# Splitting expert weights one stage earlier, and giving VectorE's small steps a PSUM operand

### What does this kernel compute?

```python
x = x + xattn(layernorm(x), ctx, ctx, mask, Wq, Wk, Wv, Wo)          # 16 heads, 56 x 1500 scores a head
x = x + ffn(layernorm(x), ...)
# inside ffn, for its input x (called z in the kernel once the attention is added):
h = rmsnorm(x) * ln1_w;  x = x + causal_self_attention(rope(h @ wq), rope(h @ wk), h @ wv) @ wo
h = rmsnorm(x) * ln2_w
probs = softmax(h @ router_w);  topv, topi = top_k(probs, 2);  topv = topv / sum(topv)
weights = sum(one_hot(topi, 8) * topv)
act = silu(h @ w_gate[e]) * (h @ w_up[e]) * weights[e]
return x + sum_e act @ w_down[e]
```

### What does the change do?

- Loads: the first duo's up weights are requested as soon as all scores are masked, ahead of the waits for the last batch's values, normalised rows and the transposes before it; the down weights and the second duo keep those waits.
- Splits of duos 0 and 1: all six parts are placed in the last batch's step (ScalarE at units 4, 5, 11, 13, 16, 18, GpSimd in the same order), where before the second duo's three parts stood in expert steps 0 to 2. GpSimd clears `moeT` after its low part of step 1 and no longer before step 0.
- The scaling of rows by the inverse root mean square goes from VectorE (two units, or one expert step) to ScalarE.
- The Newton steps keep their variance and scratch values in PSUM columns. The last pair's roots, done in one stretch at expert step 0, are spread over steps 1, 2, 2 and 3.
- Routing: logits less their maximum stay in PSUM; ScalarE writes the exponential twice, to SBUF and in place in PSUM. Each comparison reads one operand from PSUM, results go to PSUM, and the ranks are split over two units or steps (`ranks`, `sum_ranks`). Some unit numbers move by one.

```diff
-TURN_ATT_AT, WEIGH_AT = (14, 16), 18
-TAKE_AO_AT = 19
+TURN_ATT_AT, WEIGH_AT = (13, 15), 17
+TAKE_AO_AT = 18
-ROOTS_0, SCALE_0, TURN_0, LOGITS_0, EXP_0, RANK_0, PICK_0, TURN_GATES_0 = (0, 1, 2, 4), (5, 6), 8, 12, 15, 16, 18, 20
-SPLIT_0 = (4, 5, 13)
+ROOTS_0, SCALE_0, TURN_0, LOGITS_0, EXP_0, RANK_0, PICK_0, TURN_GATES_0 = (0, 1, 2, 4), 6, 8, 11, 13, (14, 15), 16, 19
+SPLIT_0 = {(0, 0): 4, (0, 1): 5, (0, 2): 11, (1, 0): 13, (1, 1): 16, (1, 2): 18}
+ROOTS_L = (1, 2, 2, 3)
-ROOTS_1, TURN_1, LOGITS_1, EXP_1, RANK_1, PICK_1, TURN_GATES_1 = (20, 21, 22), 24, 26, 27, 28, 29, 30
+ROOTS_1, SCALE_1, TURN_1, LOGITS_1, EXP_1, RANK_1, PICK_1, TURN_GATES_1 = (20, 21, 22), 22, 24, 26, 27, (27, 28), 29, 30
...
             sp.wait_ge(s_masked, CHUNKS * B)
+            load_up(0)
             sp.dma_start(rank_tri[:], t["rank_tri"]).then_inc(s_mixed, 16)
...
             sp.wait_ge(s_pT, UNITS * (B - 1))
-            for e in range(2):
-                load_duo(e)
+            load_down(0)
+            load_up(1)
+            load_down(1)
...
+            def scale_rows(c):                       # on ScalarE
+                act.wait_ge(s_root, c + 1)
+                act.wait_ge(s_z, HPAIRS * (c + 1))
+                if c:
+                    act.wait_ge(s_h2, 1)
+                for i in range(HPAIRS):
+                    nc.scalar.mul(z2[:, i, :], z[:, HPAIRS * c + i, :],
+                                  nrm[:, 3, HPAIRS * c + i:HPAIRS * c + i + 1]).then_inc(s_zn2, 1)
...
-                part = gates[0:ROWS, HPAIRS * c:HPAIRS * (c + 1), :]
+                part = routes[c][0][0:ROWS, 0:HPAIRS * E].rearrange("p (t e) -> p t e", e=E)
+                nc.scalar.activation(gates[0:ROWS, HPAIRS * c:HPAIRS * (c + 1), :], part, ACT.Exp).then_inc(s_lexp, 1)
                 nc.scalar.activation(part, part, ACT.Exp).then_inc(s_lexp, 1)
...
+            def refine(v, y, a, done):
+                then(nc.vector.tensor_tensor(a, v, y, ALU.mult))
+                then(nc.vector.scalar_tensor_tensor(out=a, in0=a, scalar=-0.5, in1=y, op0=ALU.mult, op1=ALU.mult))
+                ins = nc.vector.scalar_tensor_tensor(out=y, in0=a, scalar=1.5, in1=y, op0=ALU.add, op1=ALU.mult)
...
+            def normal_rows(i, part):                # on VectorE, for the last pair
+                v, a = (misc[1][:, 448 + 4 * k:450 + 4 * k] for k in range(2))
...
             low_normal(0)                            # on GpSimd
             split_expert(0, 2)
-            pool.wait_ge(s_y, PAIRS)
-            nc.gpsimd.memset(moeT[:], 0.0).then_inc(s_moe_set, 1)
+            for k in range(3):
+                split_expert(1, k)
             for n in range(STEPS):
-                if n in (0, 1, 2):
-                    split_expert(1, n)
                 low(n)
+                if n == 1:
+                    pool.wait_ge(s_y, PAIRS)
+                    nc.gpsimd.memset(moeT[:], 0.0).then_inc(s_moe_set, 1)
```

More of the change, by code:

```diff
@@ L69 @@
 STATS_AT, NORM_AT, TURN_ROWS_AT, QK_AT, ROPE_AT, ROT_AT = 8, (10, 11, 13), 15, 18, 19, 20
-VALUES_AT, KEYS_AT, ATTEND_AT, TURN_ATT_AT, WEIGH_AT = 2, (2, 5), (9, 11), (14, 16), 18
-TAKE_AO_AT, TURN_OUT_AT, OUT_AT = 19, 21, 23
+VALUES_AT, KEYS_AT, ATTEND_AT, TURN_ATT_AT, WEIGH_AT = 2, (2, 5), (9, 11), (13, 15), 17
+TAKE_AO_AT, TURN_OUT_AT, OUT_AT = 18, 21, 23
 SETUP_AT = 8
-ROOTS_0, SCALE_0, TURN_0, LOGITS_0, EXP_0, RANK_0, PICK_0, TURN_GATES_0 = (0, 1, 2, 4), (5, 6), 8, 12, 15, 16, 18, 20
-SPLIT_0 = (4, 5, 13)
-PROJECT_L, TURN_ROWS_L, QK_L, VALUES_L, ATTEND_L, EXP_L, TURN_ATT_L = 0, 4, 5, 6, (10, 11), 12, (13, 14)
+ROOTS_0, SCALE_0, TURN_0, LOGITS_0, EXP_0, RANK_0, PICK_0, TURN_GATES_0 = (0, 1, 2, 4), 6, 8, 11, 13, (14, 15), 16, 19
+SPLIT_0 = {(0, 0): 4, (0, 1): 5, (0, 2): 11, (1, 0): 13, (1, 1): 16, (1, 2): 18}
+PROJECT_L, ROOTS_L, TURN_ROWS_L, QK_L, VALUES_L, ATTEND_L, EXP_L, TURN_ATT_L = 0, (1, 2, 2, 3), 4, 5, 6, (10, 11), 12, (13, 14)
 WEIGH_L, TURN_OUT_L, OUT_L = 16, 18, 19
-ROOTS_1, TURN_1, LOGITS_1, EXP_1, RANK_1, PICK_1, TURN_GATES_1 = (20, 21, 22), 24, 26, 27, 28, 29, 30
+ROOTS_1, SCALE_1, TURN_1, LOGITS_1, EXP_1, RANK_1, PICK_1, TURN_GATES_1 = (20, 21, 22), 22, 24, 26, 27, (27, 28), 29, 30
 SPREAD_1 = 31
@@ L82 @@
 TURN_BACK, ADD_BACK = 41, 42
-SPLIT_1 = {(1, 0): 0, (1, 1): 1, (1, 2): 2, (2, 0): 6, (2, 1): 7, (2, 2): 8, (3, 0): 13, (3, 1): 14, (3, 2): 15}
+SPLIT_1 = {(2, 0): 6, (2, 1): 7, (2, 2): 8, (3, 0): 13, (3, 1): 14, (3, 2): 15}
 HH = HA // 2
@@ L178, in xattn_ffn_kernel @@
         gates = kept("gates", [128, PAIRS, E])
-        gate_max, gate_sum = kept("gate_max", [128, HPAIRS]), kept("gate_sum", [128, HPAIRS])
-        above, same = kept("above", [128, HPAIRS, E, E]), kept("same", [128, HPAIRS, E, E])
-        rank = kept("rank", [128, HPAIRS, E])
+        gate_sum, rank = kept("gate_sum", [128, HPAIRS]), kept("rank", [128, HPAIRS, E])
+        same = kept("same", [128, HPAIRS, E, E])
         h_hi, h_lo = kept("h_hi", [D, PAIRS * 128], F32R), kept("h_lo", [D, PAIRS * 128], F32R)
@@ L225, in xattn_ffn_kernel @@
         banks = scores + outT
+        routes = ((scores[1], scores[0]), misc)
         s_x = sem("s_x")
@@ L261, in xattn_ffn_kernel @@
         s_zn2, s_h2, s_h_hi, s_h_lo = sem("s_zn2"), sem("s_h2"), sem("s_h_hi"), sem("s_h_lo")
-        s_h2_sb = sem("s_h2_sb")
+        s_h2_sb, s_root = sem("s_h2_sb"), sem("s_root")
         s_logits, s_lmax, s_lexp, s_gates = sem("s_logits"), sem("s_lmax"), sem("s_lexp"), sem("s_gates")
@@ L350, in _, with load_up, load_down @@
                         load_mask(TILES * (b + 1) + RAW_MASKS + 1 + k)
-            def load_duo(e):
+            def load_up(e):
                 sp.dma_start(up_raw[e][:], t["w_up"][e]).then_inc(s_up_raw[e], 16)
+            def load_down(e):
                 sp.dma_start(down_raw[e][:], t["w_down"][e]).then_inc(s_down_raw[e], 16)
             sp.wait_ge(s_masked, CHUNKS * B)
+            load_up(0)
             sp.dma_start(rank_tri[:], t["rank_tri"]).then_inc(s_mixed, 16)
@@ L362, in _ @@
             sp.wait_ge(s_pT, UNITS * (B - 1))
-            for e in range(2):
-                load_duo(e)
+            load_down(0)
+            load_up(1)
+            load_down(1)
             sp.wait_ge(s_y, PAIRS)
             for e in range(2, DUOS):
-                load_duo(e)
+                load_up(e)
+                load_down(e)
             for c in range(2):
@@ L591, in turn_normal @@
                     pe.wait_ge(s_zn2, HPAIRS * c + i + 1)
-                    mm = nc.tensor.transpose((scores[0], misc[1])[c][:, 128 * i:128 * (i + 1)], z2[:, i, :], ident[:])
+                    mm = nc.tensor.transpose(routes[c][1][:, 128 * i:128 * (i + 1)], z2[:, i, :], ident[:])
                 mm.then_inc(s_h2, 1)
@@ L598, in route @@
                 for i in range(HPAIRS):
-                    mm = nc.tensor.matmul((scores[1], misc[0])[c][0:ROWS, E * i:E * i + E], hT[:, 128 * i:128 * i + ROWS],
+                    mm = nc.tensor.matmul(routes[c][0][0:ROWS, E * i:E * i + E], hT[:, 128 * i:128 * i + ROWS],
                                           router[:], start=True, stop=True)
@@ L889, in step @@
                     if last:
-                        for k in range(3):
-                            if u == SPLIT_0[k]:
-                                split_expert(0, k)
+                        for (e, k), at in SPLIT_0.items():
+                            if at == u:
+                                split_expert(e, k)
+                        if u == SCALE_0:
+                            scale_rows(0)
                         if u == TURN_0 + 1:
@@ L976, in last_pair @@
                     take_aoT(i)
+                if n == SCALE_1:
+                    scale_rows(1)
                 if n == TURN_1:
@@ L1129, in squares @@
                     .then_inc(s_square, 1)
+            def refine(v, y, a, done):
+                then(nc.vector.tensor_tensor(a, v, y, ALU.mult))
+                then(nc.vector.scalar_tensor_tensor(out=a, in0=a, scalar=-0.5, in1=y, op0=ALU.mult, op1=ALU.mult))
+                ins = nc.vector.scalar_tensor_tensor(out=y, in0=a, scalar=1.5, in1=y, op0=ALU.add, op1=ALU.mult)
+                if done is None:
+                    then(ins)
+                else:
+                    ins.then_inc(done, 1)
             def second_norm(c, part):
+                v, a = (routes[c][0][:, 448 + 4 * k:448 + 4 * k + HPAIRS] for k in range(2))
                 pairs = slice(HPAIRS * c, HPAIRS * (c + 1))
-                v, y, a = (w[:, pairs] for w in (mean_sq, inv_rms, nrm[:, 0, :]))
+                y = inv_rms[:, pairs]
                 if part == 0:
                     dve.wait_ge(s_square, HPAIRS * (c + 1))
-                    then(nc.vector.tensor_scalar(v, v, 1.0 / D, RMS_EPS, ALU.mult, ALU.add))
+                    then(nc.vector.tensor_scalar(v, mean_sq[:, pairs], 1.0 / D, RMS_EPS, ALU.mult, ALU.add))
                     rsqrt_seed(v, y, a)
                 else:
[L1140 to L1148, removed]
```

(70 more changed lines are left out.)

### Where does the old version spend its time?

One profiled execution on the slowest core, in us unless ns is written; L12 is line 12 of the kernel. 1 busy time (PEld: TensorE's weight loads), 2 busy tenths in 40 slices (PEclk: granted clock), 3 DMA queues, 4 the chain that ended last, 5 costly groups with the idle time before them and its releaser, 6 DMA issues.

```text
span 932.9 us, 14973 instructions
## 1 busy us (share of the span) xinstructions
PE 880.3 (94%) x5072; PEld 755.4 (81%) x5072; DVE 636.8 (68%) x1738; ACT 560.8 (60%) x1093; POOL 592.6 (64%) x524
## 2 busy tenths in 40 slices
PE   5899999999999999999999999999999879799797
PEld 5579888978897889788878897889788758678696
DVE  5866776776667667766776677667766756657554
ACT  3648675756575657565756575657565636655453
POOL 1956685857585758575857585758575632746454
PEclk9999999999999999999999999999999979899899
DMA  6331222221222121212121212121211121100000
GB/s 207 101 124 58 67 67 67 59 67 59 66 59 67 59 67 59 67 59 67 58 67 58 67 59 67 59 67 59 67 26 50 31 113 59 60 1 1 1 11 10
DMA packets 26693, 56.86 MB, mean 61 GB/s; under 512 B 3458, under 2 KB 20650, under 8 KB 26618
## 3 DMA queue, kind: packets, MB, share of 16 engines
q1 hardware_dynamic: 26618, 55.92, 18.8%
HBM read 55.45 MB, written 0.46 MB: 60 GB/s over the span
## 4 chain that ended last, share of the span: by engine, by line
PE 79%; DVE 7%; POOL 5%; ACT 4%; issue 3%; DMA 1%; SPq 0%; POOLq 0%; DVEq 0%; ACTq 0%
PE pT L433 15%; PE outT L448 7%; PE outT L450 7%; PE outT L449 7%; PE scores L420 7%; PE scores L422 7%; PE scores L421 7%; PE misc L405 3%; PE misc L460 3%; POOL bias_rows L1503 2%; PE misc L531 2%; POOL p_rows L1510 1%; DVE p_rows L1096 1%; PE misc L550 1%; DVE p_lo L1114 1%
## 5 line engine op out<-in xcount | busy, mean ns | idle before, releaser
L1114 DVE TENSOR_TENSOR p_lo<-pT,p_hi 125x512 fp32r<-125x512 f32 (+1 forms) x384 | 238.3, 621 | 202.3 <-ACT p_hi L799 200.6
L799 ACT CAST p_hi<-pT 125x512 fp32r<-125x512 f32 (+1 forms) x384 | 202.8, 535 | 247.6 <-PE pT L433 247.3
L1503 POOL TENSOR_SCALAR bias_rows<-raw_mask 128x1500 bf16<-128x1500 uint8 x112 | 161.7, 1443 | 188.8 <-DVE min_part L1096 173.4
L433 PEld LDWEIGHTS pT<-ident,p_rows 128*125 128x125 f32 x1344 | 195.4, 189 | 39.8 <-DVE p_lo L1114 17.2
L1096 DVE CUSTOM_DVE_ANT_0 p_rows<-scores,bias_rows 128x500 f32<-128x500 f32 x336 | 224.6, 669 | 3.7 <-PE scores L422 2.7
L433 PE MATMUL pT<-ident,p_rows 128*125 128x128 f32 x1344 | 216.6, 277 | 9.8 <-DVE p_lo L1114 9.7
L790 ACT ACTIVATE p_rows<-p_rows,min_all 128x1500 f32<-128x1500 f32 x112 | 174.1, 1555 | 22.2 <-DVE min_all L1104 22.2
L1510 POOL TENSOR_SCALAR p_rows<-p_rows,inv 128x1500 f32<-128x1500 f32 x112 | 171.9, 1536 | 23.4 <-DVE inv L1109 16.0
L420 PE MATMUL scores<-kT_hi,q_hi 128*128 128x500 f32 x336 | 158.8, 473 | 3.1 <-DVE min_part L1096 1.5
L448 PE MATMUL outT<-p_hi,v_hi 125*128 125x512 f32 (+1 forms) x384 | 148.2, 386 | 0.0
L450 PE MATMUL outT<-p_hi,v_lo 125*128 125x512 f32 (+1 forms) x384 | 141.0, 367 | 0.0
(11 more groups left out here) (194 smaller groups left out, 1270.6 us busy)
## 6 DMA issues: line engine op xcount, KB each, us to landing
raw_mask<-in_mask SPq DMA_DIRECT2D x112, 187.5 KB, 2.4
raw_kT<-in_ctxT SPq DMA_DIRECT2D x16, 750.0 KB, 4.2
raw_v<-in_ctx SPq DMA_DIRECT2D x16, 750.0 KB
up_raw<-in_w_up SPq DMA_DIRECT2D x4, 896.0 KB, 5.8
down_raw<-in_w_down SPq DMA_DIRECT2D x4, 448.0 KB, 6.5
w_q<-in_wqT SPq DMA_DIRECT2D x2, 256.0 KB, 4.4
w_k<-in_wkT SPq DMA_DIRECT2D x2, 256.0 KB, 5.1
w_vo<-in_wvT SPq DMA_DIRECT2D x1, 512.0 KB, 3.8
```

The lines of the kernel that those rows point to most:

```text
L433: mm = nc.tensor.transpose(pT[n % 2][0:KT, i * TR:(i + 1) * TR], p_rows[slot][:, j * KT:(j + 1) * KT], ident[:])
L799: nc.scalar.copy(p_hi[n % NP][:, 0:cols], pT[n % 2][0:KT, 0:cols]).then_inc(s_p_hi, 1)
L1114: nc.vector.tensor_tensor(p_lo[n % NP][:, 0:cols], pT[n % 2][0:KT, 0:cols], p_hi[n % NP][:, 0:cols], ALU.subtract).then_inc(s_p_lo, 1)
L1503: nc.gpsimd.tensor_scalar(bias_rows[n % MASKS][:], raw_mask[n % RAW_MASKS][:], -BIG, BIG, ALU.mult, ALU.add) \
```

### What were the times without the change?

| what | value |
|---|---|
| median of three timed runs | 934.08 us |
| the profiled execution, its own time | 935.35 us |
| the profiled execution, its span | 932.9 us |
| mean granted clock of TensorE over the span | 0.985 |
| busy: TensorE / VectorE / ScalarE / GpSimd | 880.3 / 636.8 / 560.8 / 592.6 us |
| last batch's step (without scores of a next batch) | about 739 to 785 us |
| expert steps | about 785 to 929 us |
| TensorE busy in 740 to 745, 745 to 750, 750 to 755 us | 3.44, 1.73, 2.49 us |
| TensorE's waits in `turn` for VectorE's low part, 740 to 790 us | 8.1 us in 4 waits |
| the two comparisons of `ranks` of the second half, 120x256, from 864.40 us | 1.34 us each |
| the next three operations of `ranks`, 120x256 too | 0.43, 0.42, 0.42 us |
| the two loads of a ScalarE function table around the second half's exponential | 1.28 us each |

### What was predicted before the run?

The prediction took TensorE to bound the kernel nearly everywhere, idling for others at three places. Its terms, 8.5 + 6 + 4.5 = 19 us, were taken as 16 us, giving 918 us, range 911 to 927 us.

### What happened to the run time?

Faster: a run takes 2.6% less time than it did.

The changed kernel takes 910.66 us (median of 4 runs, 909.45 to 910.87) beside 935.0 us for the kernel before (933.74 to 936.54): a ratio of 0.9736, with a 95% interval of 0.9717 to 0.9756, so it is 2.6% faster. The profiled execution spans 908.7 us, where before's spans 932.9 us.

A forecast was written before the change was run, and what follows sets the result against it.

The forecast's parts named there:

- three stalls of TensorE: Last batch's step, last pair's roots, second half's gates: TensorE idles 8.1, 5.11 and 6.19 us, each followed by a lower clock.
- the second half's gates: Second half's routing: of 6.19 us that TensorE is held, 3 us return, plus 1.5 us of clock.
- the key heads' wait and the tail: Wait for the last pair's key heads on GpSimd (3 us) and the kernel's end: both stay as they were.
- 128x2 numbers: Last pair's roots: a VectorE step takes 1.96 us, ending with GpSimd's 2.11 us split; PSUM operands show no such stretch.
- the two comparisons of the second half: Second half's routing: comparisons fall from 1.34 us to about 0.45 us and lie inside ScalarE's table loads.
- the last pair's roots and the moved splits: First expert steps: splits gone, operand in PSUM and roots spread return 4 us of waiting and 2 us of clock.
- the charge for ScalarE: Last batch's step: three more splits and the row scalings, about 4 us of ScalarE, charged at 1.5 us.
- 10 us for the last batch's step: Earlier load returns 6.5 of 8.1 us of waits and 3.5 us of clock; net 8.5 us after ScalarE's charge.
- the discount: Whole kernel: the 19 us sum taken as 16 us, since time freed in one place often waits at the next.
- The strongest way to a slower end: Last batch's step: ScalarE's added work delays high parts, TensorE idles, clock stays 0.50, some 940 us; chance of slower 0.03.

### Why was the prediction right in its places and wrong in its size?

**The main cause.** The largest cause of the 24.3 us is that VectorE's small operations no longer stand still while GpSimd reads SBUF. Each cost here is the difference of two ratios to the kernel before, uncertain by some 2.5 us. With the operands put back in SBUF and all else of the change kept, the kernel took 922.75 us, 12.2 us more; with the row scalings alone put back on VectorE it took 915.32 us, 5.7 us more. Undoing the early load alone took 915.99 us (5.8 us more), and putting the second duo's splits back in the expert steps 914.39 us (4.6 us more). These four sum to 28.3 us, more than the whole, because in the last batch's step load, operands and scaling each hold the same chain: undone singly they cost 6.1, 5.05 and 5.9 us of a gain of 10.85 us. Added alone to the kernel before, the operands gave 7.9 us and the moved units of the attention 2.3 us. The load and the splits were not tried alone, and neither the spreading of the last pair's roots nor that of the ranks was undone by itself.

**Right: the places.** The prediction named three stalls of TensorE, of 8.1 us (in the last batch's step), 5.1 us (at the last pair's roots) and 6.2 us (at the second half's gates), each with a low clock behind it. Of the first 0.2 us are left, the second is gone and the third is 2.6 us. It took the key heads' wait and the tail to stay, and they did (2.8 and 2.7 us, and 1.4 us in both). It said that 128x2 numbers take 1.96 us because of GpSimd's split, and in the changed kernel that step takes 0.17 us beside a GpSimd operation. It said that the two comparisons of the second half would fall from 1.34 us to about 0.45 us and lie inside ScalarE's table loads; they take 0.43 and 0.42 us, from 841.80 to 842.56 us, and a table load runs from 841.78 to 843.06 us.

**Right in size: the expert steps.** For the last pair's roots and the moved splits 6 us were foretold, and expert steps 0 to 22 became 6.5 us shorter in the profile; for the second half's gates 4.5 us, and steps 22 to 55 became 4.7 us shorter. That both came out within 0.5 us is in part luck: each of the two stretches was about 1.5 us shorter in another kernel that had the same waits and a higher clock behind one of them, as the last section shows.

**Wrong: the charge for ScalarE.** The prediction took 10 us for the last batch's step, 6.5 us of waits and 3.5 us of clock, and charged 1.5 us for ScalarE's added splits and row scalings. The step gave 10.85 us. The three splits cost 0.4 us there, since without them the step was 0.4 us shorter. The scalings are no cost but one of the parts that the gain needs: on VectorE two of them take 3.55 us while GpSimd splits weights, and the kernel takes 5.7 us more. The trace of before had the sign of it, two scalings that together take 3.11 us and end with GpSimd's splits, and two that take 0.47 us once GpSimd is at rest; the prediction's sum had no term for them.

```profile
750.15 4.14 POOL L1616 TENSOR_TENSOR up_lo<-up_raw,up_hi 128x896 fp32r<-128x896 f32 x2 [1.30 <-ACT up_hi L916]
...
751.27 3.11 DVE L1147 TENSOR_SCALAR z<-z,nrm 128x128 f32<-128x128 f32 x2
...
754.90 0.47 DVE L1147 TENSOR_SCALAR z<-z,nrm 128x128 f32<-128x128 f32 x2
```

TensorE does wait 1.1 us for ScalarE's exponential of the attention in this step, where it had not. But it waits 1.0 us without the three splits and 1.1 us with the scalings back on VectorE, so neither is the cause. Which other of the moved operations is behind it was not tried.

**Missing: the moved units in the batches.** The change moves the attention's transposes and weighing one unit earlier in every odd batch. The prediction's sum had no term for it. Moved alone in the kernel before, they gave 932.97 us beside 935.11 us, 2.3 us by the ratios and 2.0 us by the marks, and removed six waits of up to 1.1 us each.

**Wrong: the discount.** The terms made 19 us, and the prediction took 16, "since what is freed in one place often waits at the next". This is the largest step that failed. Of TensorE's waits from the last batch's step on, 24.8 us before and 9.4 us after, 15.4 us are gone, net of the new ones, where the terms had counted 13.5 us. The new ones are small: 0.6 us for the last pair's rows, where it had not waited, and 1.1 us more at the attention's transposes (1.7 beside 0.6 us). The three deductions and omissions, 1.5 us for ScalarE, 2.0 us for the units and 3 us of discount, make 6.5 of the 8.3 us between 16 and 24.3, and the rest is spread over the three places. Of these 8.3 us 0.9 us lie in the kernel before, whose median was 934.08 us when the prediction was made and 935.0 us beside the result. The range ended at 911 us and missed 910.66 us by a third of a microsecond; without the discount it would have lain 3 us lower and held the time.

**The strongest way to a slower end did not come.** ScalarE's work did not delay the high parts: from 740 to 755 us TensorE is busy for all 15 us at a clock of 1.00.

### What carries over to other kernels?

Look for VectorE operations on a few numbers whose duration is that of a GpSimd operation beside them: they cost not their own time but all large work written behind them on VectorE, and here one PSUM operand made steps of up to 1.96 us 0.16 to 0.17 us long, and ScalarE did four row scalings in 1.29 us while TensorE stayed busy. Where several causes hold one chain, undo each in the changed kernel as well as trying it alone: the operands gave 2.2 us in the last batch's step alone and cost 5.05 us there when taken away. Here a discount for "it will wait elsewhere" was the largest error, so it should be taken only from a named next wait.

### What did the runs show of the hardware?

The clock behind a wait of nearly the same length differed between kernels whose expert steps have the same code there. The second half's gates hold TensorE for 2.65 us in the changed kernel and for 2.67 us in the one that requests the up weights late. These are the stretches of busy time from that wait on, first of the changed kernel:

```profile
848.00:852.00 4.00, 3.61 (x14) 3.23 (x15) 1.57 (x5) 1.55 (x3) 0.67 (x2) 0.67 0.00 0
852.00:856.00 4.00, 4.00 (x19) 3.65 (x19) 2.06 (x4) 2.12 (x5) 2.12 (x2) 0.90 0.02 4
```

and of the kernel with the late load:

```profile
853.00:857.00 4.00, 2.84 (x16) 2.63 (x17) 2.57 (x8) 1.56 (x4) 1.31 (x1) 1.00 0.00 0
857.00:861.00 4.00, 4.00 (x21) 3.73 (x20) 2.57 (x5) 2.82 (x7) 2.30 (x2) 1.00 0.02 4
```

The one fell to the lower level for a time and the other did not, and its expert steps 22 to 55 were 1.55 us shorter (68.66 beside 70.21 us). The kernel with the second duo's splits put back did not fall either (68.68 us). The wait for the key heads shows the same. It ends at 797.66 us in the changed kernel, after 2.75 us, and at 802.30 us in the one with the scalings back on VectorE, after 2.74 us; first the changed kernel:

```profile
798.00:802.00 4.00, 4.00 (x13) 2.43 (x13) 1.25 (x2) 0.01 (x1) 1.79 (x2) 0.57 0.01 4
...
802.00:806.00 4.00, 3.70 (x17) 2.15 (x19) 1.56 (x3) 0.94 (x2) 2.45 (x3) 1.00 0.02 4
```

The second kernel's expert steps 0 to 22 were 1.6 us shorter (55.08 beside 56.64 us). Four executions of that kernel had mean clocks of 0.992 to 0.997 over the span. So 1.5 us of a single profile's difference can be this at each such wait, which is why the costs of the parts above are given by the timed ratios beside the marks. What decides it was not tried.

A PSUM operand costs VectorE next to nothing at these sizes: 0.41 to 0.43 us for 120x256 beside 0.42 to 0.43 us in SBUF with GpSimd at rest, and 0.16 to 0.17 us for 128x4 beside 0.16 us.
